# q and k as two float32r halves, with two heads side by side in 64-row tiles

**Trace summary.** How to read it: one execution, slowest core, us unless ns; L and a number is a source line. 1 busy time by engine, 2 the same in 40 slices (tenths; PEclk the granted TensorE clock), 3 DMA queues, 4 the chain that set the end, 5 groups by cost and what they waited for, 6 DMA issues and landing times. The chain is left out here.

```text
span 4798.6 us, 74984 instructions
## 1 busy us (share of the span) xinstructions
PE 3591.1 (75%) x20578; PEld 1811.6 (38%) x20578; DVE 2884.2 (60%) x5580; ACT 1911.7 (40%) x3907; POOL 1928.9 (40%) x2024
## 2 busy tenths in 40 slices
PE   3287878787878787888879797978797978423555
PEld 2133434343434343444434343434343433202333
DVE  2175757575757575757666665657575757277443
ACT  1044544444444444454535363535353535200111
POOL 5125253525252535352525253434343441104776
PEclk8688999898999899998999898999899999756777
DMA  2102222222222222222222222222222121202333
GB/s 63 62 17 87 73 87 74 83 78 71 77 78 83 76 85 75 84 73 84 67 79 77 81 67 90 65 92 67 90 67 91 60 90 59 103 0 85 110 109 93
DMA packets 253015, 365.87 MB, mean 76 GB/s; under 512 B 84027, under 2 KB 186027, under 8 KB 240208
## 3 DMA queue, kind: packets, MB, share of 16 engines
q1 hardware_dynamic: 236240, 321.91, 21.0%
q0 software_dynamic: 16384, 39.09, 2.8%
HBM read 219.04 MB, written 151.58 MB: 77 GB/s over the span
## 5 line engine op out<-in xcount | busy, mean ns | idle before, releaser
L786 ACT ACTIVATE PR<-ES 128x512 f32<-128x512 f32 (+2 forms) x2688 | 1337.4, 539 | 1544.1 <-PE ES L619 1536.1
L1079 DVE TENSOR_REDUCE mx<-MX 128x1 f32<-128x512 f32 (+3 forms) x2432 | 1528.8, 656 | 634.3 <-PE MX L653 397.5
L650 PE MATMUL MX<-KS,QS 96*128 96x512 bf16 (+3 forms) x3072 | 986.0, 345 | 525.9 <-DVE mx L1079 450.0
L902 POOL TENSOR_SCALAR_AFFINE_SELECT PR<-PR 128x512 f32<-128x512 f32 x512 | 341.6, 667 | 1701.8 <-ACT PR L786 1698.5
L619 PE MATMUL ES<-QS,KS 99*128 99x512 bf16 (+3 forms) x3072 | 968.2, 341 | 69.0 <-issue 51.5
L637 PE MATMUL OB<-PR,VS 128*32 128x512 f32 (+3 forms) x6144 | 708.9, 535 | 36.2 <-POOL PR L902 36.1
L650 PEld LDWEIGHTS MX<-KS,QS 96*128 96x128 bf16 x3072 | 305.3, 100 | 1139.4 <-DVE mx L1079 816.7
L619 PEld LDWEIGHTS ES<-QS,KS 99*128 99x128 bf16 x3072 | 296.4, 101 | 331.4 <-issue 138.1
L653 PE MATMUL MX<-causal,ident 128*128 128x128 bf16 x2048 | 417.1, 228 | 0.0
L1181 DVE TENSOR_TENSOR vrow<-SH,vm_bias 128x512 f32<-128x512 f32 x128 | 88.4, 690 | 502.0 <-DMA vmem<-vrow 422.5
L727 PE MATMUL SH<-feat,earlier 128*128 128x288 f32 x512 | 189.6, 453 | 119.0 <-DVE vrow L1181 90.4
(11 more groups left out here) (150 smaller groups left out, 4872.3 us busy)
## 6 DMA issues: line engine op xcount, KB each, us to landing
parts_d<-parts SPq DMA_DIRECT2D x64, 768.0 KB, 4.1
vmem<-vrow SPq DMA_DIRECT2D x128, 256.0 KB, 4.1
QS<-parts_d SPq DMA_DIRECT2D x64, 384.0 KB
KS<-parts_d SPq DMA_DIRECT2D x64, 384.0 KB
xh<-in_x SPq DMA_DIRECT2D x16, 1024.0 KB, 6.3
QS<-parts_d SPq DMA_DIRECT2D x64, 256.0 KB
KS<-parts_d SPq DMA_DIRECT2D x64, 256.0 KB
VS<-vmem SPq DMA_DIRECT2D x64, 256.0 KB, 3.0
```

The lines of the kernel that those rows point to most:

```text
L650: mm = nc.tensor.matmul(MX[:, c % 2, w * x:w * x + w], QS[0:SROWS, q, h0 + x, P * i:P * i + P], KS[0:SROWS, q, h0 + x, s0:s0 + w], start=T ...
L786: nc.scalar.activation(PR[:, n % 3, h0:h0 + nh, 0:w], src, ACT.Exp).then_inc(s_exp, 1)
L902: nc.gpsimd.affine_select(out=block_, in_=block_, compare_op=ALU.is_ge, fill=0.0, base=0, pattern=[[0, 4], [1, P]], channel_multiplier=-1) ...
L1079: nc.vector.tensor_reduce(mx[:, h0:h0 + nh, i, s0 // HALF], MX[:, c % 2, 0:nh * w].rearrange("p (a b) -> p a b", b=w), AX, ALU.max)\
```

**Starting point.**

| | before |
|---|---|
| time, median of 3 runs | 4817.09 us (4801.58 to 4823.35) |
| span of the profiled execution | 4798.6 us |
| TensorE busy, matmuls | 3591.1 us (75%) |
| TensorE busy, weight loads | 1811.6 us (38%) |
| VectorE busy | 2884.2 us (60%) |
| ScalarE busy | 1911.7 us (40%) |
| GpSimd busy | 1928.9 us (40%) |
| maximum reductions, line 1079 | 2432, 1528.8 us |
| mask matmuls, line 653, bfloat16 128x128 | 2048, 417.1 us |
| weight load of 96x128 bfloat16, line 650 | 100 ns |
| weight load of 128x128 float32, line 712, 1800 to 2200 us | 189 ns |
| copy into `parts`, ScalarE, line 829, 1800 to 2200 us | 640 ns |
| subtractions on GpSimd, lines 910 and 916, 1800 to 2200 us | 1155 and 1156 ns |

**Computes.**

```python
x = x + attn(layernorm(x))     # x: 16 batches x 1024 tokens x 256, float32
x = x + ffn(layernorm(x))      # gated experts, top 1024/8 tokens for each of 8 experts

# attn, H = 16 heads of dh = 16
qkv = (x @ qkv_w.T + qkv_b)
scores = einsum('bhtd,bhsd->bhts', q, k) * dh ** -0.5
scores = where(causal, -inf, scores)
seq_out = softmax(scores) @ v
...                            # a gated linear memory beside it, built from the same x
return (seq_out + gated * mem_val) @ out_w.T + out_b
```

**Change tried.** q and k are kept as two float32r parts each, a rounded one and what is left, instead of three bfloat16 parts; three products of parts stand as 48 rows (50 with the maximum, which also has two parts). Two heads of a quad use rows 0 to 63 and two rows 64 to 127 of `QS` and `KS`, and the order of matmuls alternates between the two halves, with pairs of score matmuls and pairs of chunks next to each other. A chunk holds at most two heads. A causal mask is added by two matmuls of 64 rows, of 128 and of 64 columns. The loads of `QS` and `KS` write 16 partitions each, twelve to a quad. The step that made the middle part is gone, and the value matmuls of the unit before come ahead of the last two score matmuls.

```diff
-Q_PART = [0, 0, 0, 1, 1, 2]
-K_PART = [0, 1, 2, 0, 1, 0]
-RUNS = [(0, 3), (3, 2), (5, 1)]
+
+
+Q_PART = [0, 1, 0]
+K_PART = [0, 0, 1]
 QK_TILE = [0, 2, 1, 3]
+LANE = 64
 SROWS = DH * len(Q_PART)
-MROWS = 3
+MROWS = 2
 AROWS = SROWS + MROWS
+LANE_HEADS = [0, 2, 1, 3]
...
-    return [(0, 4)] if w <= P else [(x, 1) for x in range(4)]
+    return [(0, 2), (2, 2)] if 2 * w <= HALF else [(x, 1) for x in LANE_HEADS]
...
-        CHUNKS += [(_i, _h, HALF // _w, _s0, _w) for _h in range(0, 4, HALF // _w)]
+        _n = min(2, HALF // _w)
+        CHUNKS += [(_i, _h, _n, _s0, _w) for _h in (LANE_HEADS if _n == 1 else (0, 2))]
 NCH = len(CHUNKS)
 EARLY = 10
 
-BESIDE = [3, 3, 3, 3, 3, 3, 3, 3, 4, 3, 3, 4]
+BESIDE = [3, 3, 3, 4, 3, 3, 4, 3, 4, 3, 3, 4]
 FIRST_CHUNK = [(EARLY if _u < 9 else 0) + sum(BESIDE[0 if _u < 9 else 9:_u]) for _u in range(NU)]
-assert sum(BESIDE) == NCH and sum(BESIDE[9:]) == EARLY
+assert sum(BESIDE) == NCH and sum(BESIDE[9:]) == EARLY and NCH % 2 == 0
+
+
+ES_BANKS = 3
+assert GROUPS_Q % ES_BANKS == 1
+ES_BANK = [g % ES_BANKS for g in range(GROUPS_Q - 1)] + [1]
+
+
+def last_in_bank(g):
+
+    return max(n for n in range(-GROUPS_Q, g) if ES_BANK[n % GROUPS_Q] == ES_BANK[g])
...
-    add_pieces(23 + _n + 2 * (_n // 4), ("mid", _n))
...
-        parts = sb("parts", [P, 2, 3, T], BF16)
-        qkf = sb("qkf", [P, 4, HALF])
+        parts = sb("parts", [P, 2, 2, T], F32R)
+        qkf = sb("qkf", [P, 2, HALF])
...
-        QS = sb("QS", [P, QUADS, 4, T], BF16)
-        KS = sb("KS", [P, QUADS, 4, T], BF16)
+        QS = sb("QS", [P, QUADS, 2, T], F32R)
+        KS = sb("KS", [P, QUADS, 2, T], F32R)
         VS = sb("VS", [P, 2, NT, 32, 4])
         PR = sb("PR", [P, 3, 4, HALF])
         mx = sb("mx", [P, 4, NT, 2])
         mrow = sb("mrow", [P, 4, NT])
-        mres = sb("mres", [P, 2, 4, NT])
-        mpart = sb("mpart", [P, NT, MROWS, 4], BF16)
-        mT = sb("mT", [4 * MROWS, T], BF16)
+        mparts = sb("mparts", [P, P], F32R)
+        mT = sb("mT", [4 * MROWS * NT, P])
...
+            steps.append(("scores", b, 1))
             next_chunk()
-            steps += [("scores", b, k) for k in range(1, min(groups, 2))]
+            next_chunk()
             next_piece()
-            steps += [("scores", b, k) for k in range(2, min(groups, 3))]
-            next_chunk()
-            steps += [("scores", b, k) for k in range(3, groups)]
             steps.append(("values", b, 0))
+            steps += [("scores", b, k) for k in range(2, groups)]
...
-                for at, n in RUNS:
-                    dst = slice(DH * at, DH * at + DH * n)
-                    q = parts_d[b, Q_PART[at], 64 * g:64 * g + 64, :].rearrange("(d h) t -> d (h t)", h=4)
-                    k = parts_d[b, 0:n, D + 64 * g:D + 64 * g + 64, :].rearrange("k (d h) t -> k d (h t)", h=4)
-                    sp.dma_start(QS[dst, g, :, :], q.unsqueeze(0).broadcast_to([n, DH, 4 * T])).then_inc(s_load[g], 16)
-                    sp.dma_start(KS[dst, g, :, :], k).then_inc(s_load[g], 16)
+                for at in range(len(Q_PART)):
+                    for x in range(2):
+                        dst = slice(LANE * x + DH * at, LANE * x + DH * at + DH)
+                        for tile, part, base in ((QS, Q_PART[at], 64 * g), (KS, K_PART[at], D + 64 * g)):
+                            src = parts_d[b, part, base:base + 64, :].rearrange("(d x y) t -> x d y t", x=2, y=2)
+                            sp.dma_start(tile[dst, g, :, :].bitcast(F32), src[x]).then_inc(s_load[g], 16)
...
-                    g = GROUPS_Q * q + GROUP_OF[u] + k
-                    if not (isinstance(b, int) and GROUPS_B * b + g < 3):
-                        pe.wait_ge(s_exp, GROUPS_B * b + (g - 2))
+                    g = GROUP_OF[u] + k
+                    free = GROUPS_Q * q + last_in_bank(g) + 1
+                    if not (isinstance(b, int) and GROUPS_B * b + free <= 0):
+                        pe.wait_ge(s_exp, GROUPS_B * b + free)
                     for x in range(nh):
-                        mm = nc.tensor.matmul(ES[:, g % 3, w * x:w * x + w], KS[0:AROWS, q, h0 + x, P * j:P * j + P],
-                                              QS[0:AROWS, q, h0 + x, t0:t0 + w], start=True, stop=True)
+                        lane, y = divmod(h0 + x, 2)
+                        rows_ = slice(LANE * lane, LANE * lane + AROWS)
+                        mm = nc.tensor.matmul(ES[:, ES_BANK[g], w * x:w * x + w], KS[rows_, q, y, P * j:P * j + P],
+                                              QS[rows_, q, y, t0:t0 + w], start=True, stop=True)
                     mm.then_inc(s_es, 1)
...
-                    pe.wait_ge(s_load[q], 96 * (b + 1))
+                    pe.wait_ge(s_load[q], 16 * 4 * len(Q_PART) * (b + 1))
                 if not (isinstance(b, int) and b == 0 and q == 0 and c < 2):
-                    pe.wait_ge(s_mxd, QUADS * NCH * b + (NCH * q + c - 1))
+                    pe.wait_ge(s_mxd[c % 2], QUADS * NCH // 2 * b + (NCH * q + c) // 2)
                 diagonal = s0 + w == (i + 1) * P
                 for x in range(nh):
-                    mm = nc.tensor.matmul(MX[:, c % 2, w * x:w * x + w], QS[0:SROWS, q, h0 + x, P * i:P * i + P],
-                                          KS[0:SROWS, q, h0 + x, s0:s0 + w], start=True, stop=not diagonal)
+                    lane, y = divmod(h0 + x, 2)
+                    rows_ = slice(LANE * lane, LANE * lane + SROWS)
+                    mm = nc.tensor.matmul(MX[:, c % 2, w * x:w * x + w], QS[rows_, q, y, P * i:P * i + P],
+                                          KS[rows_, q, y, s0:s0 + w], start=True, stop=not diagonal)
                     if diagonal:
-                        mm = nc.tensor.matmul(MX[:, c % 2, w * (x + 1) - P:w * (x + 1)], ident16[:, :], causal[:, :],
-                                              start=False, stop=True)
+                        all_ = slice(LANE * lane, LANE * lane + LANE)
+                        for a_ in range(2):
+                            mm = nc.tensor.matmul(MX[:, c % 2, w * (x + 1) - P + LANE * a_:w * (x + 1)], ident16[all_, a_, :],
+                                                  causal[all_, a_, LANE * a_:P], start=False, stop=(a_ == 1))
                 mm.then_inc(s_mxf, 1)
...
-                    for i in range(NT):
-                        mm = nc.tensor.transpose(SH[:, :].bitcast(BF16)[0:4 * MROWS, P * i:P * i + P],
-                                                 mpart[:, i, :, :].rearrange("p a b -> p (a b)"), ident16[:, :])
+                    mm = nc.tensor.transpose(SH[:, 0:P], mparts[:, :].bitcast(F32), ident[:, :])
...
-                    nc.scalar.activation(qkf[:, k % 4, :], SH[:, :], ACT.Identity, bias=qk_bias[:, o:o + 1], scale=scale)
+                    nc.scalar.activation(qkf[:, k % 2, :], SH[:, :], ACT.Identity, bias=qk_bias[:, o:o + 1], scale=scale)
...
-                if kind == "mid":
-                    act.wait_ge(s_rest, 8 * b + k + 1)
-                    half = k % 2
-                    nc.scalar.activation(parts[:, k // 2 % 2, 1, HALF * half:HALF * half + HALF], qkf[:, k % 4, :], ACT.Copy)\
-                        .then_inc(s_mid, 1)
...
-            def rest(b, k):
+            def low_half(b, k):
 
                 read(alone, "qk", b, k)
-                f = qkf[:, k % 4, :]
                 t = slice(HALF * (k % 2), HALF * (k % 2) + HALF)
-                nc.gpsimd.tensor_tensor(f, f, parts[:, k // 2 % 2, 0, t], ALU.subtract).then_inc(s_rest, 1)
-
-            def last_part(b, k):
-
-                alone.wait_ge(s_mid, 8 * b + k + 1)
-                t = slice(HALF * (k % 2), HALF * (k % 2) + HALF)
-                nc.gpsimd.tensor_tensor(parts[:, k // 2 % 2, 2, t], qkf[:, k % 4, :], parts[:, k // 2 % 2, 1, t], ALU.subtract)\
-                    .then_inc(s_split, 1)
...
-                    .then_inc(s_mxd, 1)
+                    .then_inc(s_mxd[c % 2], 1)
                 if c == NCH - 1:
                     max_parts(b, q)
 
             def max_parts(b, q):
 
-                begin("max", 4 * b + q, 5)
-                dve.wait_ge(s_mxd, QUADS * NCH * b + NCH * (q + 1))
+                begin("max", 4 * b + q, 2)
+                for k in range(2):
+                    dve.wait_ge(s_mxd[k], QUADS * NCH // 2 * b + NCH // 2 * (q + 1))
                 step(nc.vector.tensor_reduce(mrow[:, :, :], mx[:, :, :, :], AX, ALU.max))
                 if not (isinstance(b, int) and b == 0 and q == 0):
                     read(dve, "mt", b if q else b - 1, q - 1 if q else QUADS - 1)
-                mp = [mpart[:, :, k, :].rearrange("p i h -> p h i") for k in range(MROWS)]
-                step(nc.vector.tensor_scalar(mp[0], mrow[:, :, :], -1.0, None, ALU.mult))
-                step(nc.vector.scalar_tensor_tensor(mres[:, 0, :, :], mrow[:, :, :], -1.0, mp[0], ALU.mult, ALU.subtract))
-                step(nc.vector.tensor_copy(mp[1], mres[:, 0, :, :]))
```

(84 more changed lines are left out.)

**Estimate beforehand.** TensorE was taken to set the pace in the attention stage. Terms of -260 us (pairing), +30 us (masks) and +10 us (loads and reductions) summed to -220 us, 4597 us; the prediction was 4590 us, range 4350 to 4880 us.

**Outcome.** Run time went up by 5.7%.

The changed kernel takes 5090.05 us (5070.86 to 5124.82), where the kernel before took 4817.72 us beside it: the ratio is 1.0571, with a 95% interval of 1.0522 to 1.062. It is slower by 272 us.

What follows compares the result with a forecast made beforehand.

Steps and rivals of the forecast that it cites:

- Pairing: Score and maximum matmuls: two heads in separate row halves stream together, saving half of at most 520 us, -260 us.
- Masks: Causal masks in attention: 192 columns instead of 128, 58 us of streaming, about +30 us where they overlap.
- The loads: Score operand loads: twelve a quad instead of six, same bytes, with 128 more maximum reductions, perhaps +10 us.
- the 51.5 us: Longest wait on TensorE's side: weight loads of maximum matmuls waiting for their bank, where pairs would break up.
- What bounds the kernel: Attention stage: TensorE sets the pace, busy 7 to 8 tenths of most slices before the last five.
- The forecast's own case against itself: Score and maximum matmuls: float32r streams at float32's rate, 6144 weight loads show, +300 us, about 5100 us; slower: chance 0.20.

**Why the prediction was wrong.**

The prediction was 220 us less: -260 us for score and maximum matmuls in side-by-side pairs, +30 us for the masks, +10 us for the loads. The kernel took 272 us more.

The main cause: making q and k float32r costs 338 us, measured by keeping everything else of the change and only making them bfloat16 (5090.05 to 4752.25 us). The form of the loads gives 415 us back, measured alone in the kernel before (4812.79 to 4398.04 us). All that is left of the change, which is the 64-row halves with their pairs, the order, the masks in two pieces and the missing third part, costs about 350 us (4752.25 against 4398.04 us; both have loads of 16 partitions and bfloat16). The order alone, put into the kernel before, cost 135 us; the others were not taken apart.

Point by point:

- **Pairing, forecast at -260 us: the step that failed.** The forecast halved the time of streaming and let dearer weight loads only shave it. Half of the matmuls do pair, 95 pairs of 384 matmuls a batch. With neighbours mostly in the same half 48 pairs were left and the kernel took 5280.19 us, 190 us more. In bfloat16 the pairs bring what was forecast: the score and maximum matmuls together take 57.4 us of a batch, where they took 75.9 us before (from start to start, cut at each one's duration), some 300 us over 16 batches. In float32r they take 79.7 us, so the term is about +60 us, not -260 us. The cost of the float32r weight load is what was mis-sized. From a pair of 512 columns to the next matmul it is 0.34 us at least, not 0.22 us, where two bfloat16 matmuls one after the other took 0.44 us: the weight load of 0.19 us begins together with the pair and shows. A single one whose load shows takes 0.34 us for 0.22.
- **Masks, forecast at +30 us: mis-sized.** They went from 9.5 to 19.7 us a batch by the same count, +163 us. They are twice as many, and one costs 0.08 us on average, 0.07 us before, though half of them have only 64 columns: a mask can't be priced by its columns. With each mask again one matmul of 128 rows it was worse, 5356.42 us: each change between 64-row and 128-row matmuls costs about 0.1 us, and the clock is lower still. Such changes also came to the projections and values, which the change doesn't touch: their full-clock time rose by about 8 us a batch. That these 8 us are the changes was not tested by itself. The forecast had no term for them.
- **The clock: no term at all.** The mean granted clock of the loop fell from 0.92 to 0.87. Both kernels stand still for some 4 us at the turn of the loop and fall to half (1.2 GHz) after it. The old one is mostly back at full clock (2.4 GHz) by unit 2 of the batch and falls again around units 27, 33 and 34; the changed one is back by unit 5 or 6, and falls again in units 7 to 9, 18, 19, 25 to 27, 33 and 38. Taking for each kind of matmul what its half-clock ones last beyond its full-clock ones, the low clock cost 10.3 us a batch before and 26.5 us after, +16 us, which is about 260 us over 16 batches. It overlaps with the terms above, whose counts hold their own half-clock matmuls: at the full clock alone the score and maximum matmuls are only about 1 us a batch dearer than before. With the score matmuls of ten units issued twice, the granted clock of these units was 0.72 instead of 0.65, and the extra 40 matmuls a batch were free (5088.35 us).
- **The loads, forecast at +10 us: wrong in sign and by the largest amount.** The long wait of the value rows' store, up to 19.3 us, was in the trace and was not connected with the loads queued ahead of it. Of the 51.5 us that the forecast read as waits for a free bank, one wait of 16.4 us was this same standstill. It went: idle time of TensorE fell by 13 us a batch net, and the loop starts 44 us sooner.
- **What bounds the kernel: right, outside the standstill.** There TensorE sets the pace, and its busy time and the batch grew together.
- **The forecast's own case against itself gave 5100 us, and 5090 us was measured, in good part by luck.** It said that float32r streams at half rate, which eats what the pairs gain, and that each weight load shows, +300 us. The weight loads do show, and float32r cost 338 us. The half rate is not there: a float32r matmul of 512 columns whose load is hidden takes 0.40 us where bfloat16 takes 0.38. But it had neither the 415 us of the loads nor the 350 us of the rest, which nearly cancel.

A batch, as an account (us, mean of eleven batches, from the trace; the first two lines are matmul time from start to start cut at the duration, which differs from the busy time of the profile's windows by some tenths, and how the time is split between them depends on what counts as one kind of matmul, by about 1 us). "Loads alone" is the kernel before with only the loads in the new form, "all but float32r" the changed kernel with q and k in bfloat16:

```
                                    before   loads alone   all but float32r   after
TensorE busy, as at the full clock   195.5      195.6           192.7         212.5
added by the low clock                10.3        6.6            16.8          26.5
TensorE idle                          42.0       21.0            37.8          28.9
batch                                247.8      223.1           247.3         268.0
```

The third column against the second shows where the pairs' gain went without float32r: the busy time at the full clock is only 3 us less, since the score and maximum matmuls lose some 18 us and the masks and the untouched matmuls gain nearly as much, the low clock takes 10 us and waiting takes 17 us. float32r then adds 20 us of busy time and 10 us of low clock, and 9 us less is idle. How much of the 10 and 17 us comes from the halves, how much from the order and how much from the two-piece masks, wasn't separated. The old loads were not tried inside the changed kernel, so the 415 us hold for the kernel before.

**What to carry to other kernels.**

Two small matmuls side by side pay only what they don't give back in weight loads: count what the load takes in the new type and whether anything long runs ahead of it to hide it, and count each change between tile shapes as the 0.1 us seen here. Change one thing at a time: the loads alone would have been worth 415 us, and inside the whole change they only made a loss of nearly 690 us look like one of 272. A transfer that lands late once a batch is to be followed back through its queue, to the share of DMA engines that the transfers ahead of it use.

**What the runs showed of the hardware.**

- A float32r weight load of 128 columns takes 0.19 to 0.21 us, a bfloat16 one 0.10 us. The Trainium skill, "TensorE: Matmul & The Clock Gate", section "Weight-path perf modes — Fast Weight Load (FWL) and DoubleRow", says that the fast load is on for 128 weights whose type isn't float32. The float32r loads take as long as those of float32 here (189 ns for 128x128 in the kernel before), so the case agrees if float32r counts as float32.
- Two float32r matmuls of 512 columns side by side step on after 0.34 us, two in bfloat16 after 0.23 us; where 128-row work follows, it is 0.44 and 0.32 us.
- A batch of loads that kept 0.30 of the DMA engines busy held a 256 KB store back for 23.6 us; the same bytes in loads of 16 partitions kept all busy and were through in 25 us instead of 48, and in their stretch (1670 to 1740 us) the median store landed after 3.3 us.
- TensorE's clock can stay at half through a long stretch of nearly gapless small matmuls: in the changed kernel from 2083.4 to 2112.7 us, in which TensorE idles for under 3 us in all. With 40 more matmuls in the first ten units of a batch their mean granted clock was 0.72 instead of 0.65.
